# Attention and channel-mix layer: one of three maximum reads replaced by a fused sum over a key-difference product

## The edit

The greatest of four key blocks is found in another way in six of the 16 key tiles of a period (0, 2, 8, 10, 12 and 14). In place of the product with key block 2, TensorE multiplies the queries with the difference of key blocks 2 and 3. ScalarE takes max(difference, 0) out of the bank into SBUF, and VectorE adds the product with block 3 to that and takes the maximum in the same instruction: max(q k2, q k3) = max(q k2 - q k3, 0) + q k3. So a tile has two reads of one bank and one fused sum. In the eight odd key tiles the four banks are read by four reads of one bank; tiles 4 and 6, and the first part of the kernel, keep the pair read. GpSimd computes the key differences in high and low part (three more operations for four heads), SyncE's queue stores them and loads them beside the other operands, the weights of the second half are loaded later, and the banks of the ring are counted one by one.

```diff
-RING_CREDIT = 4
-MAX_PARTS = 3
+MAX_PARTS = 4
...
-def maxima(h, unit):
-
-    return [("max", h, unit), ("max", h, unit + 1), ("rest", h, unit + 1)]
+PLAIN = (("wide", 0, 0), ("wide", 1, 0), ("bank", 2, 1), ("bank", 3, 2))
+BANKS = (("bank", 0, 0), ("bank", 1, 1), ("bank", 2, 2), ("bank", 3, 3))
+DIFF_FIRST = (("diff", None, None), ("bank", 0, 0), ("bank", 1, 1), ("sum", 3, 2))
+DIFF_LATE = (("bank", 0, 0), ("bank", 1, 1), ("diff", None, None), ("sum", 3, 2))
+PRODUCTS = {0: DIFF_FIRST, **dict.fromkeys(range(1, TILES, 2), BANKS), **dict.fromkeys((2, 8, 10, 12, 14), DIFF_LATE)}
+DIFF_KEYS = (2, 3)
+FIRST_DIFF = TILES // 2
+RING_KINDS = ("wide", "bank", "diff", "sum")
+
+
+def maxima(h, qt, products=PLAIN):
+
+    return [(kind, h, qt, block, part) for kind, block, part in products]
 
 
 def period_ops(h):
 
     for kt in range(TILES):
         ops = []
-        owner, u = (h + 1, 2 * kt + EARLY) if kt < TILES - LEAD else (h + 2, 2 * kt + EARLY - MAX_UNITS)
+        owner, qt = (h + 1, kt + LEAD) if kt < TILES - LEAD else (h + 2, kt + LEAD - TILES)
         if owner <= LAST:
-            ops += maxima(owner, u)
-            if u + 2 == MAX_UNITS:
-                ops.append(("cut", owner, 0))
+            ops += maxima(owner, qt, PRODUCTS.get(kt, PLAIN) if h > 0 or kt >= FIRST_DIFF else PLAIN)
+            if qt + 1 == TILES:
+                ops.append(("cut", owner, None, None, None))
         if 0 < h < LAST and kt == 1:
-            ops.insert(2, ("turn", h - 1, 0))
+            ops.insert(3, ("turn", h - 1, None, None, None))
         if kt == NEG_CYCLE and h + 1 <= LAST:
-            ops.insert(1, ("negs", h + 1, 0))
+            ops.insert(2, ("negs", h + 1, None, None, None))
         yield ops
...
+RING_BANKS = 4
+DIFFS = [0, *itertools.accumulate(kind == "diff" for kind in RING)]
+READS = [0, *itertools.accumulate(kind != "diff" for kind in RING)]
+SUM_OF = [n for n, _kind in enumerate(RING) if _kind == "sum"]
...
+        k_diff = w_high[:, :, 0:TOK]
+        lead_s = late[:, QUADS // BATCH * P + DIM:QUADS // BATCH * P + DIM + TOK]
...
+            def store_diff(g):
+
+                sp.wait_ge(diff_ready, g + 1)
+                sp.dma_start(diff_d[g], diff_parts[QUAD_ROWS:]).then_inc(diff_out, DMA)
+
+            def load_diff(h, place, signal):
+
+                row = h % QUAD * HEAD_DIM
+                sp.wait_ge(diff_out, (h // QUAD + 1) * DMA)
+                first = 0
+                for _, reps in BAND_GROUPS:
+                    rows = stack_rows(place, first * HEAD_DIM, reps * HEAD_DIM)
+                    first += reps
+                    sp.dma_start(k_diff[rows, slot_of(place), :].bitcast(F32), diff_d[h // QUAD, row:row + HEAD_DIM, 0:reps, :])\
+                        .then_inc(signal, DMA)
...
             for h in range(LAST):
                 load_neg(h + 1)
+                if h % QUAD == 0 and 1 + h // QUAD < QUADS:
+                    store_diff(1 + h // QUAD)
                 if h % QUAD == 0 and 2 + h // QUAD < QUADS:
                     load_raw(2 + h // QUAD)
+                if h == ALL_HEADS - QUAD:
+                    sp.wait_ge(quad_ready, QUADS - 1)
+                    sp.dma_start(w_rkv_s[:, :, :, :], w_rkv.rearrange("w (c p) n -> p w c n", p=P)).then_inc(c_in, DMA)
                 later = h + STACKS - 1
                 if later < ALL_HEADS:
 
                     sp.wait_ge(scores_ready, item(h, TILES - 1, BLOCKS - 1) + 1)
                     after(sp, quad_ready, later // QUAD)
                     load_copy(later)
-                    sp.wait_ge(ring_filled, 2 * RING_BASE[h + 1])
+                    load_diff(later, later + 1, diff_copy_in[later % SIDES])
+                    sp.wait_ge(ring_filled, RING_BASE[h + 1])
                     for _ in load_stacks(later):
                         pass
+                    load_diff(later, later, diff_in[later % STACKS])
...
-            def maximum(k, h, unit):
-
-                buf, qt, lo = h % STACKS, unit // 2, unit % 2 * 2 * TOK
-                copy = h >= FIRST_COPY and unit < EARLY
+            def maximum(n, kind, h, qt, block):
+
+                copy = h >= FIRST_COPY and qt < LEAD
                 place = h + 1 if copy else h
                 rows, slot = stack_rows(place, 0, ROWS), slot_of(place)
-                if copy and unit == 0:
-                    pe.wait_ge(copy_in[h % SIDES], copied(h))
-                elif unit == (EARLY if h >= FIRST_COPY else 0):
-                    pe.wait_ge(stack_in[buf], stacked(h))
-                if (h, unit) == (0, TILES):
-                    pe.wait_ge(late_queries, LATE_QUERIES * DMA)
+                if n % RING_BANKS == 0:
+                    if copy and qt == 0:
+                        pe.wait_ge(copy_in[h % SIDES], copied(h))
+                    elif qt == (LEAD if h >= FIRST_COPY else 0):
+                        pe.wait_ge(stack_in[h % STACKS], stacked(h))
+                    if (h, qt) == (0, TILES // 2):
+                        pe.wait_ge(late_queries, LATE_QUERIES * DMA)
                 twin, first, last = TWINS.get(h, (h, 0, 0))
-                if h in TWINS and unit == first:
-                    pe.wait_ge(twin_in[h], 3 * PARTS * DMA)
-                for c in range(2):
-                    if c and first <= unit < last:
+                if kind == "diff":
+                    if copy:
+                        pe.wait_ge(diff_copy_in[h % SIDES], diff_copied(h))
+                    else:
+                        pe.wait_ge(diff_in[h % STACKS], diff_loaded(h))
+                    keys = k_diff[rows, slot, :]
+                else:
+                    if h in TWINS and 2 * qt + block // 2 == first:
+                        pe.wait_ge(twin_in[h], 3 * PARTS * DMA)
+                    if block % 2 and first <= 2 * qt + block // 2 < last:
                         rows, slot = stack_rows(twin, 0, ROWS), slot_of(twin)
-                    pe.wait_ge(ring_freed, 2 * k + c + 1)
-                    mm = pe.matmul(ring_ps[k % 2][:, c * TOK:(c + 1) * TOK], q_stack[rows, slot, qt * P:(qt + 1) * P],
-                                   k_stack[rows, slot, lo + c * TOK:lo + (c + 1) * TOK], start=True, stop=True)
-                    mm.then_inc(ring_filled, 1)
-                    yield
-
-            def ring_ops(ops, k):
-
-                for kind, h, unit in ops:
-                    if kind == "max":
-                        yield from maximum(k, h, unit)
-                        k += 1
+                    keys = k_stack[rows, slot, block_of(block)]
+                before = n - RING_BANKS
+                if before >= 0 and RING[before] == "diff":
+                    pe.wait_ge(lead_taken, DIFFS[before + 1])
+                elif before >= 0:
+                    pe.wait_ge(ring_freed, READS[before + 1])
+                pe.matmul(ring_halves[n % RING_BANKS], q_stack[rows, slot, qt * P:(qt + 1) * P], keys, start=True, stop=True)\
+                    .then_inc(ring_filled, 1)
+
+            def ring_ops(ops, n):
+
+                for kind, h, qt, block, _ in ops:
+                    if kind in RING_KINDS:
+                        maximum(n, kind, h, qt, block)
+                        n += 1
+                        yield
...
+            def take_lead(n):
+
+                act.wait_ge(ring_filled, n + 1)
+                if DIFFS[n] > 0:
+                    act.wait_ge(ring_freed, READS[SUM_OF[DIFFS[n] - 1] + 1])
+                act.activation(lead_s, ring_halves[n % RING_BANKS], ACT.Relu).then_inc(lead_taken, 1)
+
             def period(h):
-                for kt in range(TILES):
+                ring = RING_BASE[h]
+                for kt, ops in enumerate(period_ops(h)):
                     act.wait_ge(pv_done, h * TILES + kt + 1)
+                    kinds = ring_kinds(ops)
                     for j in range(BLOCKS):
                         if (h, kt, j) == (0, 0, 3):
                             take(len(WORK) - 1)
@@ -960,6 +1044,9 @@
                         act.wait_ge(scores_ready, n + 1)
                         act.activation(probs[:, (h * TILES + kt) % PROB_BUFS, j, :], score_ps[n % SCORE_BANKS][:, :], ACT.Exp,
                                        scale=SCALE).then_inc(exps_done, 1)
+                        if j < len(kinds) and kinds[j] == "diff":
+                            take_lead(ring + j)
+                    ring += len(kinds)
...
+            pool.memset(tile_max[:, :, :, MAX_PARTS - 1], LOWEST)
...
+            def cut_difference(g):
+
+                near, far = (raw[:, block_of(n)] for n in DIFF_KEYS)
+                high, low = diff_parts[:, 0:TOK].bitcast(F32R), diff_parts[:, TOK:2 * TOK].bitcast(F32R)
+                pool.tensor_tensor(diff_whole, near, far, ALU.subtract).then_inc(diff_step, 1)
+                pool.tensor_tensor(high, near, far, ALU.subtract).then_inc(diff_step, 1)
+                pool.wait_ge(diff_step, 2 * g + 2)
```

(131 more changed lines are left out.)

## What the kernel has to compute

```python
# x: (2, 2048, 256), 16 heads of 16 channels, all float32
q, k, v = x @ Wq + bq, x @ Wk + bk, x @ Wv + bv        # per head (b, h, s, 16)
q, k = rope(q), rope(k)                                # interleaved pairs
probs = softmax(q @ k.T / sqrt(16))                    # 2048 x 2048 for each of 32 heads
x = layernorm(x + probs @ v)                           # no scale, no shift
xr, xk = (mu * x + (1 - mu) * x_prev for mu in (mu_r, mu_k))
x = layernorm(x + sigmoid(xr @ Wr) * (square(relu(xk @ Wk)) @ Wv2))
```

## The kernel as it stood

| | |
|---|---|
| time, median of 3 (us) | 1403.23 (1402.6 to 1406.64) |
| span of the profiled execution (us) | 1402.8 |
| TensorE busy | 1386.1 us, 99% |
| VectorE busy | 1344.1 us, 96% |
| ScalarE busy | 1155.5 us, 82% |
| GpSimd busy | 383.8 us, 27% |
| chain that ended last | TensorE 49%, VectorE 41%, issue 6% |
| one head, from 1229.15 to 1267.30 us (the same place of two periods) | 38.15 us |
| granted clock of TensorE | 0.9 or more in every fortieth of the span |

### One profiled run, no edit

One profiled execution on the slowest core, in us unless ns is written; L12 is line 12 of the kernel. 1 busy time (PEld: TensorE's weight loads), 2 busy tenths in 40 slices (PEclk: granted clock), 3 DMA queues, 4 the chain that ended last, 5 costly groups with the idle time before them and its releaser, 6 DMA issues.

```text
span 1402.8 us, 28366 instructions
## 1 busy us (share of the span) xinstructions
PE 1386.1 (99%) x10960; PEld 612.4 (44%) x10960; DVE 1344.1 (96%) x1949; ACT 1155.5 (82%) x2153; POOL 383.8 (27%) x300
## 2 busy tenths in 40 slices
PE   8999999999999999999999999999999999999998
PEld 6663443344343344344343434434433443443575
DVE  6779999999999999999999999999999999999597
ACT  5348888888888888888888888888888888889555
POOL 5340432143212321143214321232211111111175
PEclk9999999999999999999999999999999999999999
DMA  7865122232223221322223222321112222201253
GB/s 230 228 163 178 28 36 38 38 98 39 39 39 99 39 33 24 87 34 38 39 39 98 39 39 39 98 35 27 27 30 39 38 38 39 47 2 26 38 116 125
DMA packets 73176, 88.59 MB, mean 63 GB/s; under 512 B 48786, under 2 KB 58642, under 8 KB 66786
## 3 DMA queue, kind: packets, MB, share of 16 engines
q1 hardware_dynamic: 72482, 86.00, 29.1%
q10 hardware_dynamic: 560, 0.79, 0.2%
HBM read 29.51 MB, written 14.16 MB: 31 GB/s over the span
## 4 chain that ended last, share of the span: by engine, by line
PE 49%; DVE 41%; issue 6%; SPq 3%; DMA 1%; ACT 0%; POOL 0%; POOLq 0%; DVEq 0%
DVE tile_max L1297 21%; DVE tile_max L1302 18%; PE scores L794 14%; PE pv_ps L690 9%; PE ring_ps L673 8%; PE pv_ps L701 8%; SPq L552 3%; PE scores L630 2%; PE ring_ps L734 1%; PE scores L855 1%; PE pv_ps L630 1%; PE pv_ps L839 1%; PE scores L839 1%; PE scores L646 1%; PE ring_ps L646 1%
## 5 line engine op out<-in xcount | busy, mean ns | idle before, releaser
L961 ACT ACTIVATE probs<-scores 128x512 f32<-128x512 f32 x1984 | 1040.0, 598 | 143.5 <-PE scores L794 143.5
L673 PE MATMUL ring_ps<-k_stack,q_stack 48*128 48x512 f32 x2048 | 700.7, 442 | 0.0
L794 PE MATMUL scores<-q_stack,k_stack 50*128 50x512 f32 x1984 | 675.1, 438 | 0.5 <-ACT probs L961 0.3
L1302 DVE TENSOR_REDUCE tile_max<-ring_ps 128x1 f32<-128x512 f32 x1024 | 650.5, 670 | 1.5 <-PE ring_ps L673 1.5
L1297 DVE TENSOR_REDUCE tile_max<-ring_ps 128x1 f32<-128x1024 f32 x512 | 617.1, 1205 | 16.8 <-PE ring_ps L673 16.6
L794 PEld LDWEIGHTS scores<-q_stack,k_stack 50*128 50x128 f32 x1984 | 319.6, 184 | 448.3 <-ACT probs L961 400.5
L673 PEld LDWEIGHTS ring_ps<-k_stack,q_stack 48*128 48x128 f32 x2048 | 325.9, 184 | 26.4 <-DVE tile_max L1297 18.3
L690 PE MATMUL pv_ps<-probs,v_aug 128*32 128x256 f32 x3952 | 315.8, 391 | 0.0
L701 PE MATMUL pv_ps<-probs,v_aug 128*32 128x512 f32 x2120 | 285.7, 606 | 4.9 <-POOL v_aug L1060 3.4
L690 PEld LDWEIGHTS pv_ps<-probs,v_aug 128*32 128x32 f32 x3952 | 78.1, 108 | 172.4 <-ACT probs L961 94.9
L1068 POOL TENSOR_TENSOR neg_cuts<-neg_max,zeros 128x16 fp32r<-128x16 f32 x31 | 6.9, 221 | 493.7 <-DVE neg_max L1285 493.7
(11 more groups left out here) (138 smaller groups left out, 652.1 us busy)
## 6 DMA issues: line engine op xcount, KB each, us to landing
k_stack<-rope SPq DMA_DIRECT2D x61, 256.0 KB, 5.5
q_stack<-rope SPq DMA_DIRECT2D x32, 256.0 KB, 4.3
k_stack<-rope SPq DMA_DIRECT2D x63, 128.0 KB, 4.8
qk_raw<-probs SPq DMA_DIRECT2D x28, 256.0 KB, 4.4
rope<-qk_raw SPq DMA_DIRECT2D x7, 1024.0 KB, 4.8
rope<-qk_raw SPq DMA_DIRECT2D x14, 512.0 KB, 6.2
q_stack<-rope SPq DMA_DIRECT2D x34, 128.0 KB, 4.9
z_s<-x_tok SPq DMA_DIRECT2D x2, 2048.0 KB, 12.3
```

The lines of the kernel that those rows point to most:

```text
L673: mm = pe.matmul(ring_ps[k % 2][:, c * TOK:(c + 1) * TOK], q_stack[rows, slot, qt * P:(qt + 1) * P], k_stack[rows, slot, lo + c * TOK:lo + ...
L794: mm = pe.matmul(score_ps[n % SCORE_BANKS][:, :], k_stack[rows, slot, kt * P:(kt + 1) * P], queries[:, j], start=True, stop=True)
L961: act.activation(probs[:, (h * TILES + kt) % PROB_BUFS, j, :], score_ps[n % SCORE_BANKS][:, :], ACT.Exp, scale=SCALE).then_inc(exps_done, 1)
L1302: dve.reduce_max(tile_max[:, h % 2, unit // 2, 1 + c:2 + c], ring_halves[k % 2 * 2 + c], AX.X)\
```

## On the chip

Slower: a run takes 0.53% more time than it did.

The changed kernel took 1411.47 us (median of 4 runs, 1410.52 to 1413.19), the kernel before 1403.12 us in the same runs: a ratio of 1.0053, 95% interval 1.0042 to 1.0065. It is half a per cent slower.

A forecast was written before the change was run, and what follows sets the result against it. With VectorE relieved, ScalarE at 4.70 us a pair, just over TensorE's 4.61, was to bound the kernel. Pairs of 37.6 to 38.2 us plus 0.2 a head moved thirty heads 10 us either way; leaning to less, 1395 us, range 1372 to 1424.

The forecast's parts named there:

- The forecast's own sum: Per head: six pairs at 4.70 to 4.80 us, two at 4.72, plus 0.2; 0.3 us less to 0.3 more.
- most of VectorE's waits on its own queue: Steady attention: most of these waits go, the ground for leaning to less time; no separate size given.
- VectorE's saving: Per head: six tiles 0.52 us less each, eight tiles about 0.07 more each; 2.6 us of about 38.15 saved.
- A pair with a difference: Six pairs a head: eight exponentials, 4.18 us, plus a copy need 4.70 us on ScalarE; put at 4.70 to 4.80.
- both gaps of ScalarE: Idle gaps of 0.21 and 0.26 us a pair: the copy fits one, the other closes as ScalarE becomes the limit.
- its way to a slower kernel: ScalarE's gaps stay, scores wait for banks freed later; some 180 copies cost 0.26 us net each: 1430 us; slower 0.34.
- The pairs without a difference: Two pairs a head at 4.72 us: 4.65 plus 0.07 for bank reads replacing the wide one.
- What VectorE's slack would give back: Transposes and reductions between the maxima, 0.95 us a head, fit VectorE's new slack; 0.2 us of it is left.

## Afterwards

### Why the prediction was wrong

It forecast 1395 us, 8 us less than before; the kernel took 8 us more. The time lies inside the range of 1372 to 1424 us, but the direction was wrong. The forecast's own sum gave a head of 37.8 to 38.4 us against 38.15 before, and 38.39 was measured, at its upper end: 1395 took the lower end, on the ground that most of VectorE's waits on its own queue would go; what came in their place was a wait for the sum's operands.

**The main cause.** The change took work off VectorE, but put ScalarE's copy into VectorE's path. From key tile 8 to key tile 15 of a head the path is: three exponentials, the copy, the fused sum, three bank reads of the odd tile, then the next difference product, which stands ahead of the whole value product and the fourth score product in TensorE's queue. Such pairs of key tiles took 4.73 to 4.83 us, in a kernel where a pair without other work took 4.65 before. With the copy cut to 8 columns the kernel took 1392.5 us, against 1411.5 for the change and 1403.7 for the kernel before beside the cut copy. With the copy whole, but VectorE reading the bank without waiting for it, it took 1402.7, 0.9982 of the kernel before beside it, where the change took 1.0053. The whole copy costs 0.69 us a head (38.39 less 37.70). Of that 0.34 is this link, nearly all of it in tiles 10 to 15 of a head; the other 0.35 goes with the copy's time on ScalarE, and 0.34 of it stands in the first pair of a head. The bank reads of the odd tiles lie on the same path: with pair reads there in their place the kernel took 1406.3 us, 1.0014 of the one before.

Point by point:

- *VectorE's saving, put at 2.6 us a head.* The terms were nearly right: the fused sum has a mean of 0.692 us where 0.685 was assumed. In one head, window by window, VectorE's busy time fell from 38.13 to 36.19 us, 1.94 us. Part of the shortfall is how busy time counts (an estimate): a sum's end overlaps the next read by 0.08 us (0.69 long, 0.61 to the next start), and six gaps of idle time undo that, some 0.5 us. Little of the saving was worth anything in the pairs with a difference, since VectorE then waited for the sum's operands, 66.6 us in all. With the wait for the copy taken out it still waited 45.6 us for the product, which TensorE makes behind the whole value product: the wait for the copy is only a part of it, and the forecast asked for neither.
- *A pair with a difference, put at 4.70 to 4.80 us (eight exponentials and a copy on ScalarE).* This is the step that failed. The lower figure agrees with what the runs show as a floor: with lighter reads on VectorE such pairs from tile 8 on took 4.69 to 4.71. But it was got for the wrong reason, by luck. The forecast had both gaps of ScalarE closing; the one of 0.21 us stayed at 0.18 to 0.21, and the nine pieces were quicker than assumed (4.52, not 4.70). And the six pairs took 4.97, 4.92, 4.73, 4.83, 4.82 and 4.76 us, 4.84 in the mean (three of them hold transposes and reductions too, for which the forecast had 0.2 us a head apart), because it asked only whether the copy had room on ScalarE and not what waits for it. Room it had, all but 0.09 us: with lighter reads on VectorE the exponential behind the copy starts 1.93 us into the pair 10/11, against 1.84 before. In the changed kernel it starts at 2.06, because the sum of the pair before is late, and behind that sum this pair's difference product, its value product and the score product that the exponential needs.
- *The first pair.* It grew most, from 4.65 to 4.97 us. There the copy follows the first exponential, the third one starts 0.48 us later (1.45 against 0.97 us), and its bank comes free too late for a score product of the next tile. Making VectorE's reads lighter or taking the sum's wait away left it at 4.96; the small copy brought it to 4.62. This is near the mechanism that the prediction named as its way to a slower kernel (score products wait for banks freed late, 0.26 us net for each copy, 1430 us in all), but at that size it is at work in one pair of eight: the six pairs together grew by under 0.2 us a head, not by 1.6.
- *The pairs without a difference, put at 4.72 us.* They took 4.65 and 4.72.
- *What VectorE's slack would give back, put at 0.75 of 0.95 us a head.* The pairs with the transposes and small reductions went from 5.26, 4.89 and 4.74 us to 4.92, 4.82 and 4.76: 0.39 us came back. The forecast had filled slack that isn't there where the extra work stands: VectorE still held the second pair above the rest (a key product of its odd tile starts 0.05 us after the read that frees its bank, and that read stands behind the transpose). The wait for the copy isn't the reason there: without it the second pair took 4.91 us.
- *The ends, not in the sum.* The first exponential starts 0.8 us later (97.52 against 96.70 us) and the stretch from the end of the last ordinary period to the end is 1.6 us longer (123.2 against 121.6). With the loads, stores and arithmetic of the differences alone, unused, the kernel took 1404.84 us, 1.0007 of the one before; the stretch at the end was 122.9 us there, but the first exponential started at 96.40. So the longer end goes with these loads, and the 0.8 us at the start isn't shown to: over the traces of all runs that start lies between 96.35 and 99.64 us.

The losses add up: 30 heads with 0.21 us more (38.39 less 38.18) are 6.3 us, and the ends 2.4: 8.7 us, where the spans differ by 8.6. Inside a head, but for rounding, the gain is 0.42 us (pairs 2/3, 12/13, and 0.01 in 4/5) and the loss 0.66 us (0.32 in 0/1, 0.07 each in 6/7 and 8/9, 0.18 in 10/11, 0.02 in 14/15). The bank reads of the odd tiles are part of it: with pair reads there the head took 38.19 us, and the read that holds the next difference product ends 0.06 us sooner behind the sum (2.43 in place of 2.49 us, tiles 10 and 11).

The Trainium skill, page "Perfetto Trace Analysis", section "Optimizing Scalar/DVE Operations", says that if VectorE is saturated, moving some of its work to ScalarE may make sense. VectorE was saturated here, 399.60 of 400 us busy between 600 and 1000 us, and its busy time did fall, to 377.50; the time rose by half a per cent. The same page, section "Optimization Strategy", advises to find the gaps on the engine that one optimizes for and what each one waits for. The gap ahead of the fused sum is the one that shows the cause here, though the profile names the copy as what ended it in 28 of 182 cases only; that 149 sums start 0.14 us behind the copy's end is what tells.

That TensorE itself allows little less than 4.6 us is what the pairs with neither maxima nor copies suggest (4.61 us in the kernel before). In none of the runs did a pair take less than that in the mean over 28 heads, but those pairs also lack TensorE's key products, so it stays an inference.

### What to carry to other kernels

When work is moved from a saturated engine to one with idle time, ask two things: whether it fits there, and at what moment the first engine gets its result back. Here the copy all but fitted into a gap of ScalarE, but its result came 2.07 us into a pair, so that VectorE went on at 2.21 and not at 1.91 us, and three reads and the next product hung on it. Compare the whole loop across engines, operand ready, read, bank free, next product, with the period, and not each engine's sum with it; and an engine that is busy in every window of a steady stretch may be only 0.04 us a pair ahead of the next limit (4.65 against 4.61 here), so price that limit (here from a stretch without maxima) before counting any gain.

### What the runs showed of the hardware beyond that

The fused add-and-maximum over 128x512, one operand in PSUM and one in SBUF, has a mean of 692 ns, against 679 for a plain maximum of the same bank in the same kernel; an 83 ns instruction that reads out the result follows it, and the next read still starts 0.61 us after the sum did (1237.97 to 1238.58). The fusion is thus as cheap here as a read. On ScalarE cutting a copy from 512 to 8 columns took its mean from 612 to 194 ns, so about a third of the copy's time doesn't go by its columns. A sum that waits for the copy started 0.14 us after the copy's end in 149 of 182 cases, and a difference product that waits for its bank 0.15 us after the end of the read that frees it (pairs from tile 8 on).
